# One integer code per chunk for three choices, with copies and leaves moved between engines

### What does this kernel compute?

```python
x = x + jnp.tanh(g_xattn[0]) * xattn(_layernorm(x), ctx_2048, mask)
x = x + jnp.tanh(g_ffn[0]) * ffn(_layernorm(x), lut, gate_idx, up_idx, down_idx)

def ffn(x, lut, gate_idx, up_idx, down_idx):          # INTER = 1376, H = 512, 16 table values
    ghost = lambda x, idx: jnp.einsum('bsh,oh->bso', x, lut[idx])
    return ghost(jax.nn.silu(ghost(x, gate_idx)) * ghost(x, up_idx), down_idx)

def xattn(hs, at, mask):                              # 16 heads of 32
    q, k, v = proj(hs, Wq, bq), proj(at, Wk, bk), proj(at, Wv, bv)
    scores = clip(where(mask, clip(q @ k.T / sqrt(32), -50, 50), -10000), -50, 50)
    probs = softmax(scores); probs = probs / (probs.sum(-1) + 1e-8)
    delta = rs * ((probs @ v) @ Wo.T + bo)            # rs = clip(residual_scale, 0, 0.3)
    return (delta - mean) / sqrt(var + 1e-5) * ln_gamma + ln_beta
```

### Which lines change?

ScalarE writes one 32-bit code per element, (index - 6) * 0x4080, instead of three choices. VectorE reads single bytes of it as choices, with a step of four bytes: byte 2 and byte 3 for the two copies over both halves, byte 0 (index parity) for the last. The leaves are dealt out anew for that: low leaves for even, high leaves for odd indices, so folds and pairs use half the index. In chunks 3, 5, ... 17 the first pair leaf is made by ScalarE, in the others by GpSimd. The values are copied out of PSUM by ScalarE without a bias; VectorE adds the value bias to the attention's output instead, one small operation per head group, and the bias row's matmuls and copy are gone. x's norm moves from VectorE to ScalarE, with the offset computed by VectorE. The slots of the interleaved steps are placed anew.

```diff
 PICKS = 3
-MASKS = 3
+BYTES = (2, 3, 0)
 LEAVES = ("low_in", "high_in", "low_mid", "high_mid", "low_out", "high_out")
 PAIRS = 2
 FOLDS = 4
 RING = 12
 SIDE = {"low_mid": 0, "high_mid": 1, "low_out": 2, "high_out": 3}
-COLUMN = {"low_mid": 1, "high_mid": 2, "low_out": 0, "high_out": 3}
-MIDDLE = (1.0, 4.0, 11.0, 14.0)
-CENTRE = 7.5
-SPREAD = (0.25, 0.1)
-MASK_BIAS = (-CENTRE * SPREAD[0], -CENTRE * SPREAD[1], -7.0)
+COLUMN = {"low_out": 0, "high_out": 1, "low_mid": 2, "high_mid": 3}
+MIDDLE = (1.0, 1.5, 6.0, 6.5)
+PAIR = (3.0, 3.5)
+
+
+
+
+CODE_STEP = 0x4080
+CODE_ZERO = 6
 TINY = 1e-36
...
 ORDER = (
-    "hs0 hs1 q0 q1 q2 q3 k00 k01 r v00 k02 k03 v01 v02 s00 k10 s01 k11 s02 pv00 k12 s03 pv01 k13 s04 v10 s05 "
+    "hs0 hs1 q0 q1 q2 q3 k00 k01 v00 k02 k03 v01 v02 s00 k10 s01 k11 s02 pv00 k12 s03 pv01 k13 s04 v10 s05 "
...
-ACT_AT = {"hs0": 1, "hs1": 1, "q0": 6, "q1": 7, "q2": 9, "q3": 10, "k00": 14, "k01": 14, "k02": 19, "k03": 22,
...
+
+BY_ACT = frozenset(range(3, 18, 2))
...
-        mask_ps = [top.enter_context(nc.psum_tensor(f"mask_ps{i}", [P, CW], fp32)) for i in range(2)]
+        code = [top.enter_context(nc.psum_tensor(f"code{i}", [P, CW], i32)) for i in range(2)]
...
 
+        def by_act(n):
+
+            return sum(1 for m in BY_ACT if m < n)
+
+        def leaves_before(n):
+
+            return len(LEAVES) * n - by_act(n)
...
+        def overwrites(engine, n):
+
+            for at, reader in last_reader:
+                if START[n] <= at < START[n + 1]:
+                    done(engine, reader)
...
-                    elif kind == "r":
-                        pe.wait_ge(bv_loaded, 16)
-                        to = begin(name)
-                        for k in range(KT):
-                            mm = nc.tensor.matmul(to[0:TP, k * P:(k + 1) * P], bv[:, k:k + 1].broadcast_to([P, TP]), ident[:],
-                                                  start=True, stop=True)
-                        mm.then_inc(unit_mm, 1)
...
-                        for g in range(NG):
-                            emptied(pe, f"pv{b}{g}")
+                        pe.wait_ge(att_done, NG * (b + 1))
...
-                                         bias=corner[:, COLUMN[leaf]:COLUMN[leaf] + 1]).then_inc(fold_done, 1)
-
-                def mask_out(n, level):
-
-                    to = mask_ps[(MASKS * n + level) % 2][:, 0:width(n)].bitcast(i32)
-                    if level < MASKS - 1:
-                        nc.scalar.activation(to, chunk_idx(n), ACT.Abs, scale=SPREAD[level],
-                                             bias=minus[:, level:level + 1]).then_inc(mask_set, 1)
-                    else:
-                        nc.scalar.activation(to, chunk_idx(n), ACT.Relu, bias=minus[:, level:level + 1])\
-                            .then_inc(mask_set, 1)
+                                         scale=0.5, bias=corner[:, COLUMN[leaf]:COLUMN[leaf] + 1])\
+                        .then_inc(fold_done, 1)
+
+                def code_out(n):
+
+                    need(act, picked, PICKS * (n - 1))
+                    nc.scalar.activation(code[n % 2][:, 0:width(n)], chunk_idx(n), ACT.Copy, scale=float(CODE_STEP),
+                                         bias=float(-CODE_ZERO * CODE_STEP)).then_inc(code_set, 1)
+
+                def pair(n):
+
+                    overwrites(act, n)
+                    nc.scalar.activation(chunk_w(n), chunk_idx(n), ACT.Identity, scale=pair_step[:, 0:1],
+                                         bias=pair_base[:, 0:1]).then_inc(pair_done, 1)
+
+                def norm():
+
+                    act.wait_ge(x_off, 1)
+                    for b in range(B):
+                        nc.scalar.activation(hs[:, b, :], x[:, b, :], ACT.Identity, scale=rstd[:, b:b + 1],
+                                             bias=off[:, b:b + 1]).then_inc(hs_done, 1)
...
+                    elif kind == "v":
+                        b, t = args
+                        nc.scalar.activation(val[b][:, t, :, :].rearrange("p h d -> p (h d)"), from_[0:TP, :], ACT.Copy)\
+                            .then_inc(freed_, 1)
...
-                act.wait_ge(pool_set, MASKS)
-
-                nc.scalar.activation(warm[:], minus[:, 0:1], ACT.Relu).then_inc(warmed, 1)
+                act.wait_ge(pool_set, 1)
+
+                nc.scalar.activation(warm[:], centre[:], ACT.Relu).then_inc(warmed, 1)
                 attend = paced(step, ACT_AT)
-                act.wait_ge(corner_done, FOLDS)
-                arrived(act, 0)
-                fold(0, 0)
-                fold(0, 1)
-                mask_out(0, 0)
-                fold(0, 2)
-                fold(0, 3)
-                mask_out(0, 1)
-                attend()
                 for n in range(NCH):
-                    more = n + 1 < NCH
-                    if more:
-                        arrived(act, n + 1)
-                        fold(n + 1, 0)
+                    arrived(act, n)
+                    if n == 0:
+                        code_out(n)
                         attend()
-                    act.wait_ge(picked, PICKS * n + 1)
-                    mask_out(n, 2)
+                        act.wait_ge(corner_done, FOLDS)
+                    if n in BY_ACT:
+                        pair(n)
+                        attend()
+                    fold(n, 0)
                     attend()
-                    if more:
-                        fold(n + 1, 1)
+                    fold(n, 1)
+                    attend()
+                    if n > 0:
+                        code_out(n)
                         attend()
-                        fold(n + 1, 2)
-                        attend()
-                        act.wait_ge(picked, PICKS * n + 2)
-                        mask_out(n + 1, 0)
-                        attend()
-                        fold(n + 1, 3)
-                        attend()
-                        act.wait_ge(picked, PICKS * n + 3)
-                        mask_out(n + 1, 1)
+                    fold(n, 2)
+                    attend()
+                    fold(n, 3)
                     attend()
                 attend(last=True)
...
                 def bends():
 
-                    first, middle, last = (lut[:, o:o + 20].rearrange("p (a c) -> p a c", a=2)[:, :, 0:4:3]
-                                           for o in range(3))
+                    first, middle, last = (lut[:, o:o + 20].rearrange("p (a c) -> p a c", a=2)[:, :, 0:2]
+                                           for o in (0, 2, 4))
 
                     def square(tile):
                         return tile.rearrange("p (a c) -> p a c", a=2)
 
                     nc.vector.tensor_tensor(square(rise[:, 0, :]), middle, first, ALU.subtract).then_inc(step_done, 1)
                     nc.vector.tensor_tensor(square(rise[:, 1, :]), last, middle, ALU.subtract).then_inc(step_done, 1)
-                    nc.vector.tensor_tensor(pair_step[:], lut[:, 7:10:2], lut[:, 6:9:2], ALU.subtract)\
+                    nc.vector.tensor_tensor(pair_rise[:], lut[:, 8:10], lut[:, 6:8], ALU.subtract)\
                         .then_inc(step_done, 1)
                     dve.wait_ge(step_done, 3)
...
+                    return code[n % 2].bitcast(u8)[:, BYTES[level]:4 * width(n):4]
+
                 def pick_both(n, level):
 
-                    choice = mask_ps[(MASKS * n + level) % 2][:, 0:width(n)].bitcast(i32)
+                    choice = choice_of(n, level)
                     nc.vector.copy_predicated(both_halves(n), choice.unsqueeze(1).broadcast_to([P, 2, width(n)]),
                                               both_leaves(n, ("low_mid", "low_out")[level])).then_inc(picked, 1)
 
-                def norm():
+                def offset():
 
                     dve.wait_ge(x_rstd, 1)
-                    for b in range(B):
-                        nc.vector.tensor_scalar(hs[:, b, :], x[:, b, :], mv[:, b, 0:1], rstd[:, b:b + 1], ALU.subtract,
-                                                ALU.mult).then_inc(hs_done, 1)
-
-                def pick(n, to, level, other):
-
-                    choice = mask_ps[(MASKS * n + level) % 2][:, 0:width(n)].bitcast(i32)
-                    nc.vector.copy_predicated(to, choice, other).then_inc(picked, 1)
+                    nc.vector.scalar_tensor_tensor(off[:], mv[:, :, 0], -1.0, rstd[:], ALU.mult, ALU.mult).then_inc(x_off, 1)
+
+                def pick_high(n):
+
+                    nc.vector.copy_predicated(chunk_w(n), choice_of(n, 2), upper[n % 2][:, 0:width(n)]).then_inc(picked, 1)
+
+                def add_bias(b, g):
+
+                    emptied(dve, f"pv{b}{g}")
+                    if b == 0 and g == 0:
+                        dve.wait_ge(bv_loaded, 16)
+                    nc.vector.tensor_scalar(att_t[b][:, g, :], att_t[b][:, g, :], bv[:, g:g + 1], 1.0, ALU.add, ALU.mult)\
+                        .then_inc(att_done, 1)
 
                 def evacuate(b, g):
...
                     dve.wait_ge(inverted, u + 1)
```

(111 more changed lines are left out.)

7 lines of the change are left out of this document (2 added, 5 removed), and 20 rows, old and new, of tables (ACT_AT, DVE_AT).

### What did one profiled run look like?

One profiled execution on the slowest core, in us unless ns is written; L12 is line 12 of the kernel. 1 busy time (PEld: TensorE's weight loads), 2 busy tenths in 40 slices (PEclk: granted clock), 3 DMA queues, 4 the chain that ended last, 5 costly groups with the idle time before them and its releaser, 6 DMA issues.

```text
span 175.1 us, 2697 instructions; the slowest of 8 cores (170.4 to 175.1 us)
## 1 busy us (share of the span) xinstructions
PE 149.5 (85%) x968; PEld 99.7 (57%) x968; DVE 144.8 (83%) x147; ACT 147.9 (84%) x186; POOL 138.4 (79%) x154
## 2 busy tenths in 40 slices
PE   0048999999999999977985669999979999999891
PEld 0037976554566646443344458489467887788450
DVE  4867597959599999999469999879998888979942
ACT  3279999999999999999923898968899999999920
POOL 6299998989998838988538378568999999899810
PEclk9999999999999999997599756999999999999998
DMA  4999998950033000600006000007000600100003
GB/s 95 251 199 309 244 272 278 260 119 13 2 51 69 4 0 4 120 0 0 0 4 120 0 4 0 0 4 120 0 0 0 95 0 0 17 0 0 4 0 105
DMA packets 5393, 12.09 MB, mean 69 GB/s; under 512 B 2627, under 2 KB 2883, under 8 KB 4868
## 3 DMA queue, kind: packets, MB, share of 16 engines
q0 software_dynamic: 1440, 4.26, 14.8%
q1 hardware_dynamic: 3940, 7.65, 14.5%
HBM read 15.25 MB, written 0.46 MB: 90 GB/s over the span
## 4 chain that ended last, share of the span: by engine, by line
PE 44%; ACT 22%; DVE 21%; issue 8%; POOL 1%; DMA 1%; DVEq 0%; POOLq 0%
PE bank_pair L410 23%; ACT ring L571 11%; DVE expanded_to L753 8%; ACT mask_ps L578 6%; PE bank_pair L496 6%; PE bank_pair L482 4%; PE bank_pair L465 3%; ACT mask_ps L581 3%; PE bank_pair L552 2%; DVE inv_den L773 2%; PE bank_pair L416 2%; PE bank_pair L491 2%; DVE prob L688 1%; PE bank_pair L507 1%; ACT q_t L629 1%
## 5 line engine op out<-in xcount | busy, mean ns | idle before, releaser
L907 POOL TENSOR_SCALAR ring<-ring,slope,height 128x1024 f32<-128x1024 f32 (+2 forms) x72 | 79.8, 1114 | 14.5 <-ACT ring L571 14.3
L753 DVE COPY_PREDICATED expanded_to<-mask_ps,ring 128x2048 f32<-128x2048 int32 (+2 forms) x36 | 81.4, 2260 | 11.1 <-POOL ring L907 5.7
L571 ACT ACTIVATE ring<-idx,corner 128x1024 f32<-128x1024 uint16 (+2 forms) x72 | 74.9, 1060 | 5.6 <-DMA idx<-in_idx 5.6
L410 PE MATMUL bank_pair<-expanded_to 128*128 128x375 f32 (+1 forms) x112 | 42.7, 532 | 0.0
L907 POOL TENSOR_SCALAR expanded_to<-idx,pair_step,pair_base 128x1024 f32<-128x1024 uint16 (+2 forms) x36 | 39.6, 1108 | 0.4
L578 ACT ACTIVATE mask_ps<-idx,minus 128x1024 int32<-128x1024 uint16 (+2 forms) x36 | 37.1, 1030 | 1.0 <-DVE expanded_to L753 0.9
L537 PEld LDWEIGHTS bank_pair<-hs_t,expanded_to 128*128 128x128 f32 (+1 forms) x176 | 27.2, 188 | 8.3 <-issue 4.9
L537 PE MATMUL bank_pair<-hs_t,expanded_to 128*128 128x112 f32 (+2 forms) x176 | 29.7, 319 | 1.9 <-DVE q_t L835 1.1
L410 PEld LDWEIGHTS bank_pair<-expanded_to 128*128 128x128 f32 (+1 forms) x112 | 20.6, 188 | 18.3 <-issue 11.2
L766 DVE COPY_PREDICATED expanded_to<-mask_ps,expanded_to 128x1024 f32<-128x1024 int32 (+2 forms) x18 | 21.8, 1211 | 0.9 <-ACT mask_ps L581 0.2
L581 ACT ACTIVATE mask_ps<-idx,minus 128x1024 int32<-128x1024 uint16 (+2 forms) x18 | 18.5, 1030 | 2.3 <-DVE expanded_to L753 2.1
(11 more groups left out here) (89 smaller groups left out, 132.9 us busy)
## 6 DMA issues: line engine op xcount, KB each, us to landing
idx<-in_idx POOLq DMA_DIRECT2D x7, 512.0 KB, 5.5
expanded_to<-in_ctx SPq DMA_DIRECT2D x2, 750.0 KB, 19.8
expanded_to<-in_wq SPq DMA_DIRECT2D x1, 1024.0 KB, 10.4
expanded_to<-in_wk SPq DMA_DIRECT2D x1, 1024.0 KB, 14.9
expanded_to<-in_wv SPq DMA_DIRECT2D x1, 1024.0 KB, 21.5
wo<-in_wo SPq DMA_DIRECT2D x1, 1024.0 KB, 14.8
x<-in_x SPq DMA_DIRECT2D x1, 448.0 KB, 5.0
q_blk<-q_t SPq DMA_DIRECT2D x8, 56.0 KB, 8.5
```

The lines of the kernel that those rows point to most:

```text
L410: mm = nc.tensor.matmul(to[0:rows, 0:cols], left(k), right(k), start=(k == 0), stop=(k == KT - 1))
L571: nc.scalar.activation(leaf_to(n, leaf), chunk_idx(n), ACT.Abs, bias=corner[:, COLUMN[leaf]:COLUMN[leaf] + 1]).then_inc(fold_done, 1)
L753: nc.vector.copy_predicated(both_halves(n), choice.unsqueeze(1).broadcast_to([P, 2, width(n)]), both_leaves(n, ("low_mid", "low_out")[leve ...
L907: nc.gpsimd.tensor_scalar(leaf_to(n, leaf), from_, times, plus, ALU.mult, ALU.add).then_inc(leaf_done, 1)
```

### What were the times without the change?

| | before |
|---|---|
| time, median of 3 runs | 183.81 us (183.48 to 184.58) |
| span of the profiled execution, slowest core (core 2) | 175.1 us |
| spans of the 8 cores | 170.4 to 175.1 us |
| busy PE / DVE / ACT / POOL | 149.5 / 144.8 / 147.9 / 138.4 us |
| mean granted TensorE clock, die 0 / die 1 | 0.963 / 0.967 |
| TensorE in 20:40 and 40:60 us | 20.00 and 20.00 us busy |
| the bias row's matmuls, L439 x8 | 1.0 us |

### What happened to the run time?

The kernel now needs 3.7% more time.

The changed kernel takes 191.28 us (median of 4 runs, 189.83 to 191.97) against 183.64 us of the kernel before: 1.037 times as long, 95% interval 1.030 to 1.044. The forecast was 176.8 us. Measured again later, against the kernel before on the same chip, the ratio was 1.045 (1.039 to 1.051).

The account below looks back on a forecast made before the run. TensorE bounds the kernel from about 123 us; earlier, stalls and low clock can be won, with VectorE limiting the gain. Terms of about 1, 0.7, 4 and 1.3 us sum to 7: 183.8 becomes 176.8 us, range 171.5 to 182.5.

Parts of the forecast that it names:

- the sum: On the path: bias-row matmuls about 1 us, start 0.7, 60 to 123 us 4, tail 1.3; together 7 us.
- eight small additions: On VectorE, set against removed value additions and norm (4.2 + 2.8 us) and bias row's copy: from 144.8 to about 139 us.
- The start: Before the first transposes, where the norm's two 1.43 us operations stand: about 0.7 us gained.
- The strongest way to end slower: Byte choices read with a four-byte step slow predicated copies; at 10%, VectorE gains 10 us, time about 187 us; slower by over 1%: 0.09.
- the three budgets: Busy time over the kernel: ScalarE from 147.9 to about 125 us, GpSimd 138.4 to about 130, VectorE 144.8 to about 139.
- the reading that TensorE limits the end: From about 123 us TensorE works off already expanded weights, busy all 20.00 us of 140:160; faster ScalarE can't shorten that.
- the middle: From 60 to 123 us: about half of the stalls and of the low clock goes, 4 us.
- the tail: At the kernel's end the last chunks arrive sooner: about 1.3 us gained.

### Why was the prediction wrong?

The forecast was 176.8 us, faster; the change made the kernel 1.037 and, measured again, 1.045 times as long. The main cause is a wait that the sum had no term for: VectorE's new additions of the value bias, from SBUF to SBUF, were held while GpSimd made leaves. One of them, 0.28 us of work, took 7.32 us, and the second output projection waited for it. With the additions read from PSUM all eight took 0.33 us, and the time fell from 199.37 to 193.24 us on one chip, in two kernels that both had the second `hs_t` copy early. (The edit also puts each addition one head group sooner; that this is not what frees them is shown in the third point below.)

- **Step that failed: "eight small additions", counted as busy time only.** The forecast set them off against the removed value additions and x's norm and concluded 139 us of VectorE; it was 149.0. With the additions read from PSUM it is 141.8; the 3 us that are left were not traced to an operation. The sum of the time had no term for a wait at the second output projection. TensorE waited there 5.58 us for VectorE, and then met a lower clock: in the two kernels just named the projection's matmuls took 8.3 us at a mean granted clock of 0.56 with the hold, and 5.7 us at 0.81 without it.
- **The relief of ScalarE made this wait long.** Before, GpSimd waited up to 1.42 us for a fold in front of each leaf near 112 us. With 22 us less on ScalarE the folds lie ready, GpSimd makes eight leaves in a row, and the addition waits for seven of them. The same additions put into the kernel before cost about 3 us, with a longest of 2.7 us. A gap is not needed for VectorE to get in: in the kernel before with the additions, and once in the changed kernel, a held addition ended between two leaves that follow each other directly, where the next leaf's fold had landed 0.6 to 1.1 us after the running leaf began, or at one of these places 0.4 us before it began. In the stretch of 7.32 us the folds had landed 3.5 us and more before. That folds lying ready explain the difference is read from the timelines; no run varied this alone.
- **Where the operands lie decides.** Over eight cores 23 of the 24 additions from SBUF that began more than 0.1 us into a leaf were held (up to 7.36 us). With the additions read from PSUM and written to SBUF, 40 of 64 began so, and none took over 0.34 us. The Trainium skill, "SBUF — State Buffer", section "Who interferes with whom", says that a `tensor_scalar` can enter a mode that takes the port pair which VectorE shares with GpSimd, and that whoever issues first has this pair for the whole instruction while the other fully blocks. The trace agrees that the additions from SBUF are blocked, but one of them was blocked over seven instructions (7.32 us).
- **The kernel before held a sign of it.** The 1.43 us that the forecast read for an operation of x's norm is the mean of 1.86 and 1.00 us. The norm runs on VectorE from SBUF to SBUF, and its longer operation began while GpSimd made two pair leaves. That it was held by them is read from the timeline; no run shows it apart.
- **The start: a gain of 0.7 us was forecast, a loss of 3.4 us came.** (An earlier start of the q matmuls was forecast, as the norm stands before them.) The norm itself did get shorter (0.81 us an operation on ScalarE, 1.43 on VectorE), but the forecast did not follow the newly placed slots. The second `hs_t` copy stood behind a fold that waits for the index load until 15.6 us, so the q matmuls began at 17.36 us instead of 13.91. TensorE has no gap in the next 45 us to make that up. Putting the copy back to slot 2 brought about 3 us (196.4 to 193.24 us, both with the additions read from PSUM). With GpSimd's root of the variance early as well they begin at 13.37 us, 0.5 us sooner than before, where 0.7 was forecast.
- **The strongest way to end slower was named wrongly.** The forecast gave a 10% slower predicated copy, and 187 us. The copies kept their speed, 2484 and 2489 ns. VectorE did reach the 149 us of that case, by chance: the held additions put them there.
- **What held: two of the three budgets, and the reading that TensorE limits the end.** ScalarE was forecast at 125 us and measured at 126.1, GpSimd at 130 and 129.1. With the two placement costs and the root's slot undone the kernel takes 179.09 against 183.97 us, about 2.5% less, where the sum had 3.8%. So a gain is there, smaller. How it divides between the middle (4 us forecast) and the tail (1.3 us forecast) stays open, because the traces differ in clock: from the second output projection to the last matmul it is 62.9 us without a wait in that kernel, partly at 0.81, and 60.0 us before at full clock, with waits of 1.14 and 0.74 us.
- **The level of 0.81 is no part of the result.** In one execution of the kernel before with the additions, cores at a granted clock of 0.96 to 0.97 took 178 to 180 us and cores at 0.83 took 194 to 196 us, with 1.00 and 0.81 granted in 40:60 us. The trace of before that the forecast used has a mean clock of 0.96, while on the chip where the ratio was 1.045 the kernel before ran at 0.89 to 0.93 and the changed one at 0.88 to 0.91. The 1.045 therefore can't come from a slower chip. Whether the ratio is the same at other clocks was not measured. The execution also shows how tightly TensorE bounds this kernel.

### What carries over to other kernels?

Before small operations are moved to VectorE, look whether both their source and destination lie in SBUF and whether GpSimd runs there without gaps: here they cost between one leaf (up to 1.1 us) and seven (7.3 us), not their own 0.3 us. Or read them from PSUM. Look at the shortest and the longest of a group of equal operations and not at their mean alone: 1.86 and 1.00 us stood behind 1.43. Relieving one engine can take away the moments at which another one's operations slipped in. And where a change places interleaved steps anew, follow for each of the first steps which load the operation ahead of it waits for: an in-order engine passes that wait on.

### What did the runs show of the hardware?

- An SBUF-to-SBUF addition of 112 columns on VectorE (0.28 us) was held 7.3 us, over seven successive GpSimd instructions of 1.2 us; others got in after one (0.80 and 0.96 us), once with the next GpSimd instruction following directly. The same work from PSUM took 0.33 us, also where it began more than 0.1 us into a GpSimd leaf (40 of 64, over eight cores).
- After 4.5 us in which TensorE was busy for 0.05 us, the granted clock was 0.56 on average, and ten matmuls took 8.3 us, against 5.7 us at 0.81 where the wait was missing.
- Predicated copies read their choice as single bytes out of 32-bit PSUM words, with a step of four bytes, at the speed of 32-bit choices (2484 and 2489 ns for 2048 columns).
- In dense matmul stretches cores showed a granted clock of 0.81, between the two levels of 1.2 and 2.4 GHz. In one execution cores 0 and 1 stayed at 1.00 in 40:60 us while core 3 of the same die was at 0.81. The Trainium skill, "TensorE: Matmul & The Clock Gate", section "Seeing it yourself", tells of such a third state at 13/16, which a peak-current limit puts on the whole die once three of its cores run dense matmuls. The level agrees with this trace (0.81), but here two cores of that die were spared.
